# A transformer of four layers on one core: experts, their combination and the next normalisation in one block

## The chip, the cores and the metric

One core of a Trainium2 chip runs the whole network in one launch. The metric is the device time of that launch in microseconds. Engines: TensorE (PE, its weight loads PEld), VectorE (DVE), ScalarE (ACT), GpSimd (POOL) and SyncE (SP), which only issues transfers here. A trailing q (POOLq, PEldq) is an engine's sequencer.

## The reference

`x` is 4 sequences of 512 tokens of width 256, and `ctx` has the same shape. Four layers; each adds a cross-attention and then a feed-forward part, both on a normalised `x` (mean taken off, divided by the standard deviation). The feed-forward parts of layers 0, 1 and 2 are mixtures of experts with two experts per token:

```python
x = x + L0_xattn(layernorm(x), ctx, ctx, mask, ...)       # 16 heads of 16
x = x + L0_ffn(layernorm(x), ...)     # small attention, then 8 experts 256-512-256, top 2
x = x + L1_xattn(layernorm(x), ctx, ctx, mask2, ...)      # 16 heads of 64, causal
x = x + L1_ffn(layernorm(x), ...)     # 8 experts 256-1024-256, top 2, capacity 256, + bias
x = x + L2_xattn(layernorm(x), ctx, ...)                  # similarity attention
x = x + L2_ffn(layernorm(x), ...)     # 16 gated experts 256-128-256, top 2, + a shared one
x = x + L3_xattn(layernorm(x), ctx, ...)                  # 16 heads of 16
x = x + L3_ffn(layernorm(x), ...)     # mixtures of 12 matrices
# of a mixture of experts:
y[token] = sum over its two experts k of wk[token, k] * expert_k(xn[token])
```

## The kernel before

Tokens lie in 16 tiles of 128 (`x[:, t, :]`, t = 0..15), four tiles to a sequence (a group). The program is a row of stages. Each stage is a block: every engine has its own instruction list in it, written out by hand and ordered by semaphores, and at the end of the block each engine drains and all meet at a barrier (the profile shows this as line 49). So nothing of a stage begins before all of the former is over, transfers excepted whose semaphore is waited for later. When more than 100 semaphores have been used, the exit of a stage clears them (lines 53 and 54).

A mixture of experts in layer 0 or 2 goes: the normalised rows are written to DRAM (`token_rows`), a router sorts the (token, expert) pairs into tiles of one expert each, `tile_experts` works through these tiles, and `combine` gathers. In `tile_experts` (40 tiles in L0, 48 in L2) GpSimd gathers the rows of a tile with an indirect DMA (in L2 they were gathered in the stage before), TensorE transposes them (line 1306), multiplies with `wa` of the tile's expert (`go_up`, line 1315), transposes the hidden values (1325) and multiplies with `wd` (`go_down`, 1334). The four steps are software-pipelined: in step s TensorE turns tile s, does `up` of s-2, turns the hidden values of s-4 and does `down` of s-6. The expert's number is a register of TensorE's sequencer, read from `expert_of` by `value_load` in `go_up` (line 1313) and once more in `go_down` (line 1332). ScalarE applies the activation and evicts the turned hidden values; VectorE evicts the turned rows, multiplies the gate (L2) and evicts the results, which GpSimd scatters to `token_results` with an indirect DMA per tile (line 1285). At the end GpSimd waits for all scatters (1297). Layer 1 has fixed capacity: `slot_experts` does one expert after the other on 256 slots for each of the two choices, with 64 indirect DMAs of GpSimd, its weights double-buffered by SyncE.

`combine` is a block by itself: SyncE loads the first-choice results and ScalarE's queue the second-choice ones, four transfers of 512 KB each (line 1429); VectorE adds the bias row where there is one (1447), then for each tile and each choice `x += y * wk` (1455). `layernorm` is the next block: VectorE takes statistics of all 16 tiles (112, 115, 117), ScalarE the square root (141), VectorE normalises all (121), TensorE transposes group by group (134), ScalarE evicts (149, or 151 with scale and bias). SyncE meanwhile issues what the caller hands over as `ahead` (104): in L3 the six weight loads and four of the context.

`project_rows` has such a list too (line 830). The one before the L0 experts loads the expert weights (16 transfers of 512 KB) and, last, the transposed context `cT` for L1 and L2; the next block loads the scale and bias of its normalisation (102).

## Time and profile before

| what | value |
|---|---|
| median of 3 runs | 3075.6 us (3071.35 to 3077.15) |
| profiled execution | 3074.45 us, of which span 3072.7 us |
| PE / PEld busy | 2483.3 us (81%) / 1568.0 us (51%) |
| DVE / ACT / POOL busy | 1533.6 (50%) / 926.3 (30%) / 526.4 us (17%) |
| granted TensorE clock, mean | 0.89 |
| DMA | 185.19 MB, mean 60 GB/s |

The span is the time from the first to the last instruction of the program. Busy shares are averages over all stages, with different limits in each; "idle before" in a row is the time for which that engine had nothing to do ahead of the row, with what ended it.

### The profile page before, as it was taken

Reading aid. Unit: us, or ns where it says so; the run is one execution under the profiler, and the core shown is the slowest. Engines: PE = TensorE matmul, PEld = TensorE weight load, DVE = VectorE, ACT = ScalarE, POOL = GpSimd, SP = SyncE. Lnnn points to the kernel's source line nnn. Section 1 sums busy time; section 2 is a strip of 40 time slices with the busy share of each in tenths; the row PEclk is TensorE's granted clock in tenths of the full one; section 3 lists DMA queues with packets and bytes.
Section 4 is the critical chain, followed back from the end, with each engine's and each line's share of the span. In section 5 each row is a group of like instructions: output and inputs, shape, how many; then the busy total and the mean of one; then the engine's idle time right before and its main releaser. Section 6 shows DMA issues by size and latency. Waiting matters only on the chain. (4 is left out here: it accounts for less than half of the span.)

```text
span 3072.7 us, 35948 instructions
## 1 busy us (share of the span) xinstructions
PE 2483.3 (81%) x11453; PEld 1568.0 (51%) x11480; DVE 1533.6 (50%) x4483; ACT 926.3 (30%) x2136; POOL 526.4 (17%) x652
## 2 busy tenths in 40 slices
PE   6899963579439999999669948686984799689999
PEld 3334441446325566565546635373652233368888
DVE  5277755532455555556321043425445687465455
ACT  3256631122135544545211102101112477300100
POOL 3022200034102222222022210004242311000000
PEclk9899986689759999999779978787997899889899
DMA  6532100412220000000213320002514522000001
GB/s 227 171 85 69 45 6 5 168 54 64 76 105 1 1 1 1 1 1 1 83 41 117 118 82 1 16 28 72 127 58 158 160 80 69 18 13 18 18 18 35
DMA packets 157855, 185.19 MB, mean 60 GB/s; under 512 B 19156, under 2 KB 133984, under 8 KB 157020
## 3 DMA queue, kind: packets, MB, share of 16 engines
q1 hardware_dynamic: 136728, 136.37, 14.2%
q0 software_dynamic: 14176, 40.08, 4.1%
q10 hardware_dynamic: 6768, 6.45, 0.6%
q8 instruction: 97, 1.59, 0.2%
q14 instruction: 86, 0.70, 0.1%
HBM read 137.70 MB, written 45.14 MB: 60 GB/s over the span
## 5 line engine op out<-in xcount | busy, mean ns | idle before, releaser
L1991 POOL TENSOR_SCALAR L1a_prob<-L1a_prob,L1a_rec 128x128 f32<-128x128 f32 (+3 forms) x128 | 143.2, 1119 | 528.2 <-DVE L1a_rec L1915 519.2
L543 DVE CUSTOM_DVE_ANT_0 L0at_junk<-L0at_sq,L_neg_q 128x512 bf16<-128x512 f32 x256 | 167.8, 688 | 80.6 <-PE L0at_sq L440 80.5
L1895 DVE CUSTOM_DVE_ANT_0 L1a_prob<-L1a_sq,L1x_am 128x128 f32<-128x128 f32 (+3 forms) x256 | 112.7, 486 | 152.6 <-PE L1a_sq L1775 152.6
L539 DVE TENSOR_REDUCE L3at_rowmax<-L3at_sq 128x1 f32<-128x512 f32 x256 | 161.3, 683 | 53.2 <-PE L3at_sq L440 52.4
L2397 PE MATMUL L3fm_pp<-L3f_w,L3f_xnT 128*128 128x256 f32 x768 | 168.9, 381 | 0.0
L2397 PE MATMUL L3fm_pp<-L3f_w,L3fm_hT 128*128 128x256 f32 x768 | 168.8, 384 | 0.0
L2005 ACT ACTIVATE L1a_prob<-L1a_prob,L1a_neg 128x128 f32<-128x128 f32 (+3 forms) x256 | 140.1, 550 | 89.0 <-DVE L1a_en L1905 89.0
L590 ACT ACTIVATE L0at_prob<-L0at_sk 128x512 f32<-128x512 f32 x256 | 139.2, 599 | 65.7 <-PE L0at_sk L467 55.8
L2397 PEld LDWEIGHTS L3fm_pp<-L3f_w,L3fm_hT 128*128 128x128 f32 x768 | 147.9, 193 | 21.1 <-issue 0.6
L2397 PEld LDWEIGHTS L3fm_pp<-L3f_w,L3f_xnT 128*128 128x128 f32 x768 | 145.8, 191 | 19.4
L590 ACT ACTIVATE L3at_prob<-L3at_sk 128x512 f32<-128x512 f32 x256 | 134.6, 603 | 45.7 <-PE L3at_sk L464 45.1
L2469 DVE SCALAR_TENSOR_TENSOR x<-L3fm_pp,L3f_wts,x 128x256 f32<-128x256 f32 x192 | 92.9, 484 | 75.9 <-PE L3fm_pp L2397 75.9
L2023 ACT ACTIVATE L1a_probT<-L1a_tp 128x512 f32<-128x512 f32 (+3 forms) x256 | 98.1, 435 | 96.0 <-PE L1a_tp L1790 91.4
L2463 DVE SCALAR_TENSOR_TENSOR L3f_h<-L3fm_pp,L3f_wts,L3f_h 128x256 f32<-128x256 f32 x176 | 85.1, 484 | 69.5 <-PE L3fm_pp L2397 69.5
L1537 PE MATMUL L1fe_up<-L1fe_xT,L1f_wa 128*128 128x512 f32 x256 | 113.4, 602 | 1.7 <-DVE L1fe_xT L1578 0.9
L1549 PE MATMUL L1fe_down<-L1f_wd,L1fe_hT 128*128 128x256 f32 x512 | 111.7, 379 | 0.0
L1790 PE MATMUL L1a_tp<-ident,L1a_prob 128*128 128x128 f32 x640 | 103.6, 288 | 8.2 <-DVE L1a_prob L1925 4.1
L440 PE MATMUL L3at_sq<-L3at_ks,L3at_qs 96*128 96x512 bf16 x256 | 90.7, 404 | 16.7 <-DMA L3at_ks<-k_parts 16.5
L1549 PEld LDWEIGHTS L1fe_down<-L1f_wd,L1fe_hT 128*128 128x128 f32 x512 | 96.9, 190 | 13.3 <-issue 0.5
L141 ACT ACT_TABLE_LOAD x9 | 11.5, 1283 | 303.3 <-PEq L49 303.3
L1412 POOL DMA_INDIRECT L2f_xr<-token_rows,L2f_token_at x48 | 45.4, 946 | 320.6 <-POOLq L49 306.3
L464 PE MATMUL L0at_sk<-L0at_qs,L0at_ks 108*128 108x512 bf16 x256 | 98.2, 384 | 1.9 <-POOL L0at_qs L644 0.3
(549 smaller groups left out, 4929.1 us busy)
## 6 DMA issues: line engine op xcount, KB each, us to landing
L1f_wa<-in_L_w SPq DMA_DIRECT2D x8, 1024.0 KB, 9.2
L1f_wd<-in_L_w SPq DMA_DIRECT2D x8, 1024.0 KB, 6.0
L0at_qs<-q_parts SPq DMA_DIRECT2D x96, 64.0 KB, 2.4
L0at_ks<-k_parts SPq DMA_DIRECT2D x96, 64.0 KB, 2.4
L3at_qs<-q_parts SPq DMA_DIRECT2D x96, 64.0 KB, 2.3
L3at_ks<-k_parts SPq DMA_DIRECT2D x96, 64.0 KB, 2.3
L3f_w<-in_L_W SPq DMA_DIRECT2D x24, 256.0 KB, 2.7
v_padded<-L0pj_vt POOLq DMA_DIRECT2D x16, 256.0 KB, 3.4
```

The lines of the kernel that those rows point to most:

```text
L464: last = nc.tensor.matmul(sk[k % NS][:, :], ks[0:KR + MR, n % R, h, t * P:(t + 1) * P], qs[0:KR + MR, n % R, h, :], start=True, stop=(mask ...
L539: ins = nc.vector.tensor_reduce(dst, sq[k % NS][:, :], AX.X, ALU.max)
L543: ins = nc.vector.tensor_tensor_reduce(junk[:, k % 2, :], sq[k % NS][:, :], masks["neg_q"][:, (n // NG) * QT + t, :], 1.0, 3.0 * BIG, ALU. ...
L590: nc.scalar.activation(prob[:, u // GH, u % GH, i, :], sk[k % NS][:, :], ACT.Exp).then_inc(s_exp, 1)
L1537: last = nc.tensor.matmul(up[k % NU][:, :], wa[:, e % 2, c, f * P:(f + 1) * P], xT[:, e % 2, c, :], start=(c == 0), stop=(c == DC - 1))
L1549: last = nc.tensor.matmul(down[m % 4][:, :], hT[:, e % 2, f, i * P:(i + 1) * P], wd[:, e % 2, f, :], start=(f == 0), stop=(f == FT - 1))
L1790: last = nc.tensor.transpose(tp[j % 2][:, r * P:(r + 1) * P], prob[:, n % 2, h, at:at + P], ident[:, :])
L1895: nc.vector.tensor_tensor_reduce(prob[:, n % 2, h, tri_at(t)], sq[h][:, AT[t]:AT[t] + (t + 1) * P], am[:, n // NP, tri_at(t)], 1.0, 3.0 * BIG,
L1991: ins = nc.gpsimd.tensor_scalar(u, u, rec[:, 1, t:t + 1], None, ALU.mult)
L2005: nc.scalar.activation(u, u, ACT.Exp, bias=neg[:, n % 2, h, t:t + 1], accum_out=tot[:, n % 2, h, t:t + 1])
L2023: nc.scalar.activation(probT[:, h, t, t * P:S], tp[i % 2][:, t * P:S], ACT.Identity).then_inc(s_ta, 1)
L2397: last = nc.tensor.matmul(pp[n % RP][:, :], src[:, c, t * P:(t + 1) * P], w[:, k % RW, c, :], start=(c == 0), stop=(c == DC - 1))
```

## The change

`combine` and the `layernorm` after it go into the block of the experts, as a class `Collect` whose parts are appended to the engines' lists. SyncE and ScalarE's queue wait for the scatters and load the results, into the experts' weight buffers (L0, L1) or the gathered rows (L2). ScalarE scales the first choice by its weight, GpSimd adds it to `x`, VectorE adds the second choice with one multiply-add per tile, takes the statistics and normalises, group by group; TensorE transposes into the two `up` banks, ScalarE evicts (`scaled(g)` scales four tiles of a group, `turned(g)` evicts two banks to `xnT`). GpSimd no longer waits for the scatters. In `tile_experts` TensorE looks the expert number up once per tile, right after the `up` of the tile before, and keeps it for `down`. The bias additions of L1 go into the expert loop. One buffer each for `xn`, `xnT` and `cT` lives through the whole program; two later loads of the context disappear. L3's weights are loaded by `load`, a block with nothing else in it, which no longer waits for them.

```diff
@@ tile_experts
-        up = [st.ps(f"up{i}", [P, F]) for i in range(2)]
+        up = [st.ps(f"up{i}", [P, S]) for i in range(2)]
+        collect = Collect(st, ys, *after, ident, up)
+        def all_put(queue):
+            for i in range(RY):
+                queue.wait_ge(s_st[i], 16 * ((N - i + RY - 1) // RY))
@@ sync
+            all_put(sp)
+            collect.load(sp, 0)
@@ gpsimd
-            for i in range(RY):
-                pool.wait_ge(s_st[i], 16 * ((N - i + RY - 1) // RY))
+            collect.first(nc, pool)
@@ tensor: go_up and go_down
-                e = pe.value_load(expert_of[0:1, j:j + 1], min_val=0, max_val=E - 1)
+                e = expert[j]
...
-                e = pe.value_load(expert_of[0:1, j:j + 1], min_val=0, max_val=E - 1)
+                e = expert.pop(j)
@@ tensor: loop
+            look_up(0)
             for s in range(N + DOWN):
...
                 if UP <= s < N + UP:
                     go_up(s - UP)
+                    if s - UP + 1 < N:
+                        look_up(s - UP + 1)
                 if HIDDEN <= s < N + HIDDEN:
                     turn_hidden(s - HIDDEN)
...
+            pe.wait_ge(s_h, N)
+            collect.tensor(nc, pe)
@@ scalar
+            all_put(act)
+            collect.load(act, 1)
+            collect.scalar(nc, act)
@@ vector
+            collect.vector(nc, dve)
@@ in place of combine
+class Collect:
+    def load(self, queue, k):
+        for g in range(B):
+            queue.dma_start(self.y[k][:, g * QT:(g + 1) * QT, :], rows(self.ys[k * T + g * S:k * T + (g + 1) * S, :])
+                            ).then_inc(self.s_y[k][g], 16)
+    def first(self, nc, pool):
+        for t in range(NT):
+            pool.wait_ge(self.s_scaled, t + 1)
+            nc.gpsimd.tensor_tensor(self.x[:, t, :], self.x[:, t, :], self.y[0][:, t, :], ALU.add).then_inc(self.s_first, 1)
+    def vector(self, nc, dve):
+        own = InOrder(dve, self.s_own)
+        def normalize(g):
+            r = slice(g * QT, (g + 1) * QT)
+            dve.wait_ge(self.s_std, g + 1)
+            own.after(nc.vector.reciprocal(self.rstd[:, r], self.std[:, r]))
+            for t in range(g * QT, (g + 1) * QT):
+                nc.vector.tensor_scalar(self.xn[:, t, :], self.x[:, t, :], self.mv[:, t, 0:1], self.rstd[:, t:t + 1],
+                                        ALU.subtract, ALU.mult).then_inc(self.s_norm, 1)
+        for g in range(B):
+            dve.wait_ge(self.s_y[1][g], 16)
+            for t in range(g * QT, (g + 1) * QT):
+                dve.wait_ge(self.s_first, t + 1)
+                nc.vector.scalar_tensor_tensor(self.x[:, t, :], self.y[1][:, t, :], self.wk[:, t, 1:2], self.x[:, t, :],
+                                               ALU.mult, ALU.add).then_inc(self.s_x, 1)
...
+            if g >= 1:
+                normalize(g - 1)
+        normalize(B - 1)
+    def tensor(self, nc, pe):
...
+    def scalar(self, nc, act):
...
+        scaled(0)
+        for g in range(B):
+            if g + 1 < B:
+                scaled(g + 1)
+            r = slice(g * QT, (g + 1) * QT)
+            act.wait_ge(self.s_var, g + 1)
+            nc.scalar.activation(self.std[:, r], self.ve[:, r], ACT.Sqrt).then_inc(self.s_std, 1)
+            if g >= 1:
+                turned(g - 1)
+        turned(B - 1)
@@ slot_experts: the same ends of the lists, and
+            sp.dma_start(vb[:, :], vec.partition_broadcast(P)).then_inc(s_vb, 16)
...
+                for t in range(2 * e, 2 * e + 2):
+                    nc.vector.tensor_tensor(x[:, t, :], x[:, t, :], vb[:, :], ALU.add).then_inc(s_vx, 1)
@@ load
-            for dst, src in pairs:
-                sp.dma_start(dst, src).then_inc(s_ld, 16)
-            sp.wait_ge(s_ld, 16 * len(pairs))
+            for dst, src, done in pairs:
+                sp.dma_start(dst, src).then_inc(done, 16)
@@ network
+        norm = sb("norm", [P, 2, NT * D])
+        xn = norm[:, 0, :].rearrange("p (t d) -> p t d", t=NT)
+        xnT = norm[:, 1, :].rearrange("p (c n) -> p c n", c=DC)
+        cT = sb("cT", [P, DC, T])
@@ xattn16 (L0 and L3)
+                    if masked:
+                        ahead += [(cT[:, :, g * S:(g + 1) * S], cols(a["ctxT"][:, g * S:(g + 1) * S]), s_ctx)
+                                  for g in range(B)]
+                        layernorm(nc, name + "ln", x, xn, xnT, ident, None, s_x, s_known, ahead)
+                    else:
+                        load(nc, name + "ld", ahead)
@@ L0
-            project_rows(nc, "L0f4", xnT, a["L0_proj"], residual, [(dst, src, s_we) for dst, src in loads] +
-                         [(cT[:, :, :], cols(a["ctxT"]), s_ct)])
+                project_rows(nc, "L0f4", xnT, a["L0_proj"], residual, [(dst, src, s_we) for dst, src in loads])
```

## Rows read from the trace of the kernel before

**Rows 1.** Timeline, join after the L1 experts (start us, us, engine, line, operation [idle before])

```profile
1800.54 0.97 POOL L1503 DMA_INDIRECT token_results<-L1fe_y,L1f_result_at  x1 [2.48 <-DVE L1fe_y L1586]
...
1814.30 5.45 DVE L1447 TENSOR_TENSOR x<-x,L1fc_vb 128x256 f32<-128x256 f32 x16 [14.04 <-DMA L1fc_vb<-in_L_bias]
1819.67 14.74 DVE L1455 SCALAR_TENSOR_TENSOR x<-L1fc_y,L1f_wk,x 128x256 f32<-128x256 f32 x32
...
1834.74 5.32 DVE L112 BATCH_NORM_STATS2 L2ln_stats<-x 128x6 f32<-128x256 f32 x16 [0.32 <-PEq L49]
...
1842.04 5.26 DVE L121 TENSOR_SCALAR L2y_xn<-x,L2ln_mv,L2ln_rstd 128x256 f32<-128x256 f32 x16
...
1849.99 0.34 SPq L2068 DMA_DIRECT2D L2s_w<-in_L_wsim  x1
```

**Rows 2.** Block ends on GpSimd, and its gathers in L2 (min/median/max ns, starts us)

```profile
L49 POOLq DRAIN  x2: 40/3312/6585, 807.7 to 814.4; - x2
...
L49 POOLq DRAIN  x2: 34/2657/5280, 1803.2 to 1808.6; - x2
...
L49 POOLq DRAIN  x1: 3978/3978/3978, 2316.2 to 2316.2; - x1
...
L49 POOLq DRAIN  x1: 28111/28111/28111, 2152.5 to 2152.5; - x1
...
L1412 POOL DMA_INDIRECT L2f_xr<-token_rows,L2f_token_at x48: 942/946/980, 2107.8 to 2166.6; - x48
```

**Rows 3.** L2 tile loop: the lookups from 2210 to 2300, then a late `down`

```profile
L1313 PEldq TENSOR_LOAD <-L2f_expert_of x39: 297/502/556, 2209.9 to 2299.2; - x39
...
L1332 PEldq TENSOR_LOAD <-L2f_expert_of x38: 297/302/311, 2211.1 to 2298.2; - x38
...
2309.82 0.30 PEld L1334 LDWEIGHTS L2fe_down<-L2f_wd,L2fe_hT 128*128 128x128 f32 x2 [0.71 <-issue]
```

**Rows 4.** Timeline, one `down` of eight matmuls in the L0 tile loop

```profile
725.25 1.89 PE L1334 MATMUL L0fe_down<-L0f_wd,L0fe_hT 128*128 x8
```

**Rows 5.** Timeline, join after the L0 experts

```profile
814.47 2.53 SPq L1429 DMA_DIRECT2D L0fc_y<-token_results  x4
...
820.09 14.76 DVE L1455 SCALAR_TENSOR_TENSOR x<-L0fc_y,L0f_wk,x 128x256 f32<-128x256 f32 x32 [15.38 <-DMA L0fc_y<-token_results]
...
850.19 0.35 SPq L1624 DMA_DIRECT2D L1m_later<-in_c_later  x1
```

**Rows 6.** Groups by form: what one operation costs (busy us, mean ns)

```profile
L652 POOL TENSOR_TENSOR L0at_share<-L_vmasked,L0at_em 128x272 f32<-128x272 f32 x16 | 10.5, 659 | 15.8 <-ACT L0at_em L608 15.8
...
L1991 POOL TENSOR_SCALAR L1a_prob<-L1a_prob,L1a_rec 128x256 f32<-128x256 f32 x32 | 33.9, 1059 | 3.0
...
L2023 ACT ACTIVATE L1a_probT<-L1a_tp 128x256 f32<-128x256 f32 x64 | 24.4, 381 | 5.6 <-PE L1a_tp L1790 1.0
```

**Rows 7.** Timeline, normalisation and start of L3's projections

```profile
2342.54 0.37 SPq L104 DMA_DIRECT2D L3a_wq<-in_L_wq  x1
...
2344.96 0.43 SPq L104 DMA_DIRECT2D L3a_bv<-in_L_bv  x1
...
2355.86 2.06 ACT L149 ACTIVATE L3a_xnT<-L3ln_tp 128x512 f32<-128x512 f32 x4 [0.16 <-PE L3ln_tp L134]
...
2361.07 0.75 DVE L217 TENSOR_SCALAR L3pj_full<-L3pj_pj,L3a_bqk 128x512 f32<-128x512 f32 x1
```

**Rows 8.** Landing of the broadcast row L3wo_bb; clearing of semaphores after the L2 experts

```profile
DMA to landing us min/median/max: 3.0/3.0/3.0
...
L53 POOLq EVENT_SEMAPHORE_RANGE_CLEAR  x3: 134/175/413, 2320.6 to 2321.4; - x3
```

**Rows 9.** Timeline, stages ahead of the L0 experts

```profile
573.64 1.42 SPq L830 DMA_DIRECT2D later_cT<-in_ctxT  x1
...
584.24 5.79 PE L134 MATMUL L0f_tp<-ident,L0f_xn 128*128 128x128 f32 x32 [12.74 <-DVE L0f_xn L121]
...
586.48 5.46 ACT L151 ACTIVATE L0f_xnT<-L0f_tp,L0f_wb 128x512 f32<-128x512 f32 x8 [3.99 <-DMA L0f_wb<-in_L_ln2b]
```

More of the change, by code:

```diff
@@ L1461, in slot_experts @@
+def slot_experts(nc, name, xd, written, ys, at, buffers, w1, w2, func, ident, vec, after, later=()):
     E, _, F = w1.shape
@@ L1486, in _ @@
                 sp.dma_start(dst, src).then_inc(done, 16)
+            all_put(sp)
+            collect.load(sp, 0)
         @block.gpsimd
@@ L1512, in _ @@
                 put(e)
-            for i in range(2):
-                pool.wait_ge(s_st[i], 16 * QT * (E // 2))
+            pool.wait_ge(s_vx, NT)
+            collect.first(nc, pool)
         @block.tensor
@@ L1569, in _ @@
                 nc.scalar.activation(hT[:, e % 2, f, :], up[k % NU][:, :], func).then_inc(s_h, 1)
+            all_put(act)
+            collect.load(act, 1)
+            collect.scalar(nc, act)
         @block.vector
@@ L1594, in _ @@
             done(E - 1)
+            collect.vector(nc, dve)
 HB = 64
```

201 lines of the change are left out of this document (102 added, 99 removed).

## The prediction, written before the changed kernel was run

> **What bounds the kernel now.** First the page: TensorE is busy for four fifths of the span, and the chain of waits that ended last explains only the last eighth of it. There is no single bound; the layers run one after another, so I read the timeline stretch by stretch at the places the diff touches. These are three joins (end of a mixture of experts, its combination, the next normalisation), the two tile loops, and two changes of loads.
>
> At a join TensorE does nothing. In L1 the last scatter of results starts at 1800.54 and TensorE's next real stage begins at 1849.99 [rows 1]: about 49 us, in series. GpSimd first spends 5.28 us on a DRAIN at the end of the block [rows 2], then the results are loaded, then VectorE alone adds the bias (5.45), does 32 multiply-adds (14.74), and the statistics and normalisation. The DRAINs after L0 (6.585) and L2 (3.978) are the same thing. They go with the number of indirect DMAs in the block: 80, 64 and 48, so 82, 83 and 83 ns each. Every one of them begins when all scatters have landed, so data that could be loaded lies waiting for it.
>
> In the tile loops TensorE's own instruction stream matters. In L2 the tile period is (2299.2-2209.9)/38 = 2.35 us [rows 3]. A 256-column matmul streams at (1.89-0.38)/7 = 0.216 us [rows 4]; a tile has 6 of these and 3 transposes of half the columns, an estimate of 1.6 us. So 0.7 us of each tile is not matmul. A tile of L0 has 8 of them, 4 of double length and 6 transposes: 8x0.216+4x0.43+6x0.108 = 4.1 us, more than any lookup beside it, and the lookup is hidden there.
>
> **The change part by part.** *The loads start before the DRAIN.* SyncE and ScalarE now wait for the scatters themselves. In L0 they can start near the DRAIN's start, 807.7, in place of 814.47 [rows 2, 5]; I take 807.6. In L1 near 1803.1, in L2 near 2316.1. The DRAIN moves to the end of the new block, where GpSimd is done some 9 us before the last eviction (below): hidden if it keeps its 82 ns per DMA, which is 6.6 us. Bound from the other side: beside VectorE and with transfers in flight the DRAIN of the 48 gathers lasted 28.1 us from 2152.5, 13.1 of it behind the last gather [rows 2]. Those gathers had not been waited for, unlike the scatters here, so I take the lower end; the upper (0.27 us per DMA, 80 DMAs, 21.8 us) would leave 12 us exposed in L0, 8 in L1, 4 in L2.
>
> *The join itself.* First results arrive 5.6 us after the first issue (814.47 to 820.09 [rows 5]), limited by 4 MB in flight; the same now (1 us to either side if the first of eight lands otherwise). Call it A. Before, from A to the next stage: 850.19-820.09 = 30.1 us [rows 5]. After, VectorE has 16 multiply-adds instead of 32. The first tile needs a scaling on ScalarE (128x256 took 0.38) and an addition on GpSimd. No 128x256 addition of GpSimd is shown: a 128x272 one took 0.66, a 128x256 tensor_scalar 1.06 [rows 6]; I take 0.66, the same operation. So VectorE starts at A+1.2, is paced by GpSimd at 0.7 per tile, and is done with group 0 at A+3.8. A group's statistics: 1.33 (5.32/16 each [rows 1]) plus aggregates and three hand-overs; the stretch from statistics to normalisation was 7.30 for all tiles, so 2.0 per group. Groups 1 to 3 take 4x0.46 (14.74/32) + 2.0 + normalising the previous group 4x0.33 and a reciprocal, 1.6: 5.4 each, 16.3. The last normalisation with its square root in series 1.9, then transposes and evictions 2.2 as before, boundary 0.3. Sum A+26.5. The ScalarE order (scale ahead, square root, evict) is not late: group 3 is scaled by A+15, GpSimd has added it by A+17, VectorE wants it at A+16.6. Upper bound with additions of 1.06: +2.4 per join.
>
> L0: next stage at 807.6+5.6+26.5 = 839.7 against 850.19: **10.5**.
> L1: the 16 bias additions (5.45) and their vector, which landed only at 1814.3 [rows 1], go under the expert loop, where VectorE mostly waits for matmuls. 1803.1+5.6+26.5 = 1835.2 against 1849.99: **14.8**.
> L2: evictions end at 2316.1+5.6+26.2 = 2347.9. Here the change loses a cover: the six weight loads of L3 were issued under the normalisation (2342.54 to 2345.39 [rows 7]); now they are alone in `load`. Last issue +2.4, a broadcast row lands in 3.0 [rows 8], TensorE's first products 2.0 after, so the first L3pj_full at +7.9 or 2355.9, against 2361.07 [rows 7]: 5.2. Between DRAIN and loads stood a clearing of semaphores, 2320.6 to past 2321.4 [rows 8], about 1.3 us. It will happen at some other exit, so I subtract it: **3.9**; 1.3 more or less if one clearing falls away or is added. The four context loads of L3 vanish at no price, the weights being last.
>
> *Stages before the L0 experts.* The issue of the 2 MB context load held SyncE from 573.64 to 575.06 after the expert weights [rows 9]. The stage ends 1.4 earlier. The next stage's scale and bias stood behind that load, and ScalarE waited for them until 586.48. Its first four transposes had begun at 584.24 and take about 1.2, so 1.1 of that wait goes. Together **2.5**.
>
> *One lookup per tile.* With nothing to cover it, a `down` of two matmuls cost 0.30+0.71 = 1.01 us, and the 0.71 was idle before its weights [rows 3]; in the last rows of the loop only `down` is left. That is one lookup: TENSOR_LOAD 0.30, register operations, an assertion. Each tile has two, the one for `up` with a load of 0.50. The period of 2.35 is thus 0.7+0.9 of lookup and about 0.75 of waits and address registers, all serial in the sequencer. One lookup removed leaves 1.65, the matmul stream asks for 1.6; the remaining lookup now follows `up`, whose products (0.87) cover it. They will not interlock perfectly: 1.75 taken. Bounds: 2.15 (the period if only a hidden part goes) to 1.62. Over 48 tiles with a slow beginning and three short last tiles: 0.6x46 = **28**; bounds 10 and 34. In L0: nothing, since the sequencer is ahead there; bounds a loss or gain of 0.05 per tile, 2 us.
>
> Shared buffers themselves: no instruction, nothing.
>
> Sum: 10.5+14.8+3.9+2.5+28 = 59.7. The profiled execution took 3074.45 (span 3072.7), 1.15 below the median 3075.6; so 3014.8 in its terms, about 3016 as a median.
>
> **A rule against it.** VectorE's 32 multiply-adds ran in 14.74 us with GpSimd idle [rows 1]; no row shows both at once on such operands. The Trainium skill, page "SBUF — State Buffer", section "Who interferes with whom", says that a Vector instruction with two SBUF inputs and a GpSimd one that reads SBUF exclude each other for the whole instruction. Exactly these pairs meet in the new join. By the rule these pairs go one after the other, which is the mechanism of the third rival, priced there from rows.
>
> **Rivals.**
> 1. *Most of a lookup is free.* The L2 period stays near 2.15 because a register load (0.30 to 0.56 [rows 3]) is lengthened by something that a second load doesn't cause and that stays. For it: that spread. Against: the last tiles, where a lookup is bare. Gain 10 instead of 28: 3034.
> 2. *The DRAIN comes out at the end of the join*, 12+8+4 = 24 us as above, half of it likely: 3028 to 3040.
> 3. *VectorE and GpSimd wait for each other* in the join. Group 0 pays 0.66+0.48 per tile instead of 0.7 (1.8 us), other groups two collisions: 3 us a join, 9 in all: 3025.
> 4. *Slower.* The DRAIN's steps are locked out by VectorE's work one for one (0.48 us each, the length of a multiply-add): 38, 31 and 23 us, beginning at A+17, so 29, 22 and 14 exposed, 65 in all: the gains of 60 turn into a loss of 5, or 3081. It decides from about 0.46 us per DMA (exposures of 60 in all); the profile's worst is 0.27.
>
> **Chances.** Forecast (3005 to 3021) 0.50; rival 1 0.17, rival 2 0.13, rival 3 0.14, slower 0.03, something else 0.03. Range for 8 in 10: 3000 to 3040; its lower end is both terms at their better bound (34 for the lookups, joins 3 us shorter each). A measurement tells 0.2%, 6 us: faster 0.95, same 0.02, slower 0.03.
>
> **What will show it.** Right: first loads of results at most 0.5 us after the last scatter landed; GpSimd's additions of 0.6 to 0.7; join from A to the next stage 26 to 27; L2 tile period 1.65 to 1.85, L0's still 4.1; DRAIN of 4 to 7 us inside the join. Wrong: a period above 2.1; a GpSimd DRAIN that ends after ScalarE's last eviction; multiply-adds stretched to 0.8 or more beside GpSimd; L3's first product more than 8 us behind the last eviction.

## The result, and the profile after

The changed kernel takes 3024.05 us (median of 4 runs, 3021.46 to 3024.71) where the kernel before, on the same chip, takes 3073.47 (3068.14 to 3077.15): a ratio of 0.9839, 95% interval 0.9822 to 0.9856. That is 49 us faster. The forecast was 3016, its range 3000 to 3040.

The head of the page of the kernel after (busy us, share of the span, number of instructions; then the granted clock in 40 slices):

```profile
span 3019.7 us, 35730 instructions
...
PE 2470.8 (82%) x11480; PEld 1571.6 (52%) x11480; DVE 1522.5 (50%) x4453; ACT 950.0 (31%) x2193; POOL 563.2 (19%) x700
...
PEclk9889986679859999999869987786997899889999
```

The averages show little here: the span is 53.0 us shorter and no engine's busy time moved by more than 37 us. GpSimd and ScalarE took on work (526 to 563 us and 926 to 950), but the gain is waiting that went away, and it has to be looked up at its places.

**The tile loop of layer 2.** Lookups from 2187 to 2252 in the kernel after (min/median/max ns, first and last start), then the busy time in a stretch of the loop, then one tile and a half of its timeline (start us, us). They answer [rows 3].

```profile
L1310 PEldq TENSOR_LOAD <-L2f_expert_of x40: 296/300/310, 2187.9 to 2250.9; - x40
```

```profile
core 0: us, PE busy (x) PEld busy (x) DVE busy (x) ACT busy (x) POOL busy (x), PEclk, DMA share, GB/s
2190.00:2250.00 60.00, 60.00 (x333) 50.71 (x332) 34.98 (x111) 16.49 (x74) 33.62 (x35) 1.00 0.22 76
```

```profile
2220.28 0.38 PE L1317 MATMUL L2fe_tp<-ident,L2f_xr 128*128 128x128 f32 x2
2220.50 1.03 PE L1326 MATMUL L2fe_up<-L2f_wa,L2fe_xT 128*128 x4
2221.37 0.27 PE L1336 MATMUL L2fe_th<-ident,L2fe_h 128*128 128x128 f32 x1
2221.48 0.60 PE L1345 MATMUL L2fe_down<-L2f_wd,L2fe_hT 128*128 x2
2221.91 0.38 PE L1317 MATMUL L2fe_tp<-ident,L2f_xr 128*128 128x128 f32 x2
```

The period is (2250.9-2187.9)/39 = 1.62 us, against 2.35 before. TensorE is busy in all 60 of 60 us (its ends are modelled); no gap is left between the matmuls. The load of the `up` lookup fell from a median of 0.50 to 0.30 us. The last scatter of the block, before and after:

```profile
2313.53 0.97 POOL L1285 DMA_INDIRECT token_results<-L2fe_y,L2f_result_at  x1 [0.30 <-DMA token_results<-L2fe_y,L2f_result_at]
```

```profile
2267.71 0.96 POOL L1292 DMA_INDIRECT token_results<-L2fe_y,L2f_result_at  x1 [0.30 <-issue]
```

From the block's start to this scatter the experts of layer 2 now take 2267.71-2179.70 = 88.0 us; before it was 2313.53-2195.86 = 117.7. That is **29.7 us** of the 53. A clearing of semaphores of 1.3 us now stands at the start of this block; before it stood in the join behind it [rows 8]. So the loop itself gained 31.0 us, and the join owes 1.3 us of its gain to the clearing that left it.

**The join after layer 0's experts** (timeline of the kernel after, VectorE, ScalarE, GpSimd and SyncE; start us, us, and idle time before it). It answers [rows 5].

```profile
801.03 0.97 POOL L1292 DMA_INDIRECT token_results<-L0fe_y,L0h_result_at  x1 [0.76 <-DVE L0fe_y L1421]
803.51 2.67 SPq L1455 DMA_DIRECT2D L0h_wa<-token_results  x4
...
808.59 1.71 ACT L1515 ACTIVATE L0h_wa<-L0h_wa,L0h_wk 128x256 f32<-128x256 f32 x4 [12.85 <-DMA L0h_wa<-token_results]
809.18 6.23 POOL L1461 TENSOR_TENSOR x<-x,L0h_wa 128x256 f32<-128x256 f32 x8 [7.18 <-ACT L0h_wa L1515]
810.02 3.44 DVE L1478 SCALAR_TENSOR_TENSOR x<-L0h_wa,L0h_wk,x 128x256 f32<-128x256 f32 x4 [9.27 <-POOL x L1461]
...
815.35 2.67 DVE L1478 SCALAR_TENSOR_TENSOR x<-L0h_wa,L0h_wk,x 128x256 f32<-128x256 f32 x4
...
821.37 1.67 DVE L1478 SCALAR_TENSOR_TENSOR x<-L0h_wa,L0h_wk,x 128x256 f32<-128x256 f32 x4
...
824.64 2.87 POOL L1461 TENSOR_TENSOR x<-x,L0h_wa 128x256 f32<-128x256 f32 x4 [5.35 <-ACT L0h_wa L1515]
824.79 0.60 DVE L1488 TENSOR_SCALAR L0fe_c_ve<-L0fe_c_mv 128x4 f32<-128x4 f32 x1
825.51 2.47 DVE L1471 TENSOR_SCALAR norm<-x,L0fe_c_mv,L0fe_c_rstd 128x256 f32<-128x256 f32 x4
...
831.61 1.38 DVE L1471 TENSOR_SCALAR norm<-x,L0fe_c_mv,L0fe_c_rstd 128x256 f32<-128x256 f32 x4
...
836.91 0.60 ACT L1509 ACTIVATE norm<-L0fe_up 128x512 f32<-128x512 f32 x1 [0.26 <-PE L0fe_up L1501]
...
838.08 0.35 SPq L1714 DMA_DIRECT2D L1m_later<-in_c_later  x1
```

The last scatter of the kernel before, and the ends of the join in layer 1 of the kernel after:

```profile
804.98 0.97 POOL L1285 DMA_INDIRECT token_results<-L0fe_y,L0f_result_at  x1 [0.76 <-DVE L0fe_y L1402]
```

```profile
1789.52 0.97 POOL L1585 DMA_INDIRECT token_results<-L1fe_y,L1f_result_at  x1 [2.49 <-DVE L1fe_y L1672]
...
1825.68 0.34 SPq L2157 DMA_DIRECT2D L2s_w<-in_L_wsim  x1
```

From the last scatter's start to the next stage it is 37.05 us now (801.03 to 838.08) and was 45.2 (804.98 to 850.19): 8.2 less. In layer 1, 1789.52 to 1825.68 is 36.2 against 49.45: 13.3 less. In layer 2, counted to the first L3pj_full, 2267.71 to 2313.95 is 46.2 against 47.5: 1.3 less. Look at one operation at two places: four multiply-adds on VectorE take 3.44 or 2.67 us while GpSimd adds (3.53 and 2.13 in layer 1), and 1.67 when it doesn't; four normalisations 2.47 and 1.38.

**GpSimd's DRAIN at the blocks' ends** (kernel after, min/median/max ns, first and last start), which answers [rows 2]:

```profile
L49 POOLq DRAIN  x2: 41/4184/8328, 825.8 to 837.7; - x2
...
L49 POOLq DRAIN  x2: 41/3533/7025, 1813.7 to 1825.7; - x2
...
L49 POOLq DRAIN  x2: 41/2879/5717, 2292.7 to 2304.5; - x2
```

They end at 834.1, 1820.7 and 2298.5, each 3 to 6 us ahead of ScalarE's last eviction (837.5 in layer 0). They are hidden.

**The books.** Loop of layer 2, 29.7; joins 8.2, 13.3 and 1.3; loop of layer 0 from block start to last scatter (173.4 to 172.1) 1.3; the two stages ahead of it, 22.67 to 21.29 and 16.74 to 16.40, 1.7. Together 55.5. The span fell by 53.0. The other 2.5 is the sum over all stages whose code did not change, which went both ways; the largest are layer 1's router 3.0 longer, similarity 2.6 longer, layer 2's shared expert 2.6 longer, its normalisation and router 2.4 longer; layer 3's last mixture 3.7 shorter, its attention 2.3 shorter. Whether the change did that is asked of the experiments below.

### The profile page after: what moved, and what is told of

It reads as the page before. It is cut to its first block and busy times, and to the rows that moved or that the text cites. A ratio compares the mean times of both kernels' runs of the same rounds, so it can differ in the third digit from the quotient of the medians.

```text
span 3019.7 us, 35730 instructions
## 1 busy us (share of the span) xinstructions
PE 2470.8 (82%) x11480; PEld 1571.6 (52%) x11480; DVE 1522.5 (50%) x4453; ACT 950.0 (31%) x2193; POOL 563.2 (19%) x700
## 5 line engine op out<-in xcount | busy, mean ns | idle before, releaser
L2486 PE MATMUL L3fm_pp<-L3f_w,norm 128*128 128x256 f32 x768 | 168.5, 380 | 0.0
L2486 PEld LDWEIGHTS L3fm_pp<-L3f_w,norm 128*128 128x128 f32 x768 | 145.4, 191 | 19.4
L2112 ACT ACTIVATE L1a_probT<-L1a_tp 128x512 f32<-128x512 f32 (+3 forms) x256 | 98.2, 435 | 96.1 <-PE L1a_tp L1879 91.5
L2552 DVE SCALAR_TENSOR_TENSOR norm<-L3fm_pp,L3f_wts,norm 128x256 f32<-128x256 f32 x176 | 85.1, 483 | 69.5 <-PE L3fm_pp L2486 69.5
L440 PE MATMUL L3at_sq<-L3at_ks,L3at_qs 96*128 96x512 bf16 x256 | 90.3, 402 | 17.0 <-DMA L3at_ks<-k_parts 16.7
L1631 PEld LDWEIGHTS L1fe_down<-L1f_wd,L1fe_hT 128*128 128x128 f32 x512 | 96.8, 190 | 13.3 <-issue 0.5
L440 PE MATMUL L0at_sq<-L0at_ks,L0at_qs 96*128 96x512 bf16 x256 | 89.9, 401 | 10.6 <-DMA L0at_ks<-k_parts 10.5
```

Of the source, the lines that this page charges most:

```text
L440: nc.tensor.matmul(sq[k % NS][:, :], qs[0:KR, n % R, h, t * P:(t + 1) * P], ks[0:KR, n % R, h, :], start=True, stop=True).then_inc(s_sq, 1)
L1631: last = nc.tensor.matmul(down[m % 4][:, :], hT[:, e % 2, f, i * P:(i + 1) * P], wd[:, e % 2, f, :], start=(f == 0), stop=(f == FT - 1))
L2486: last = nc.tensor.matmul(pp[n % RP][:, :], src[:, c, t * P:(t + 1) * P], w[:, k % RW, c, :], start=(c == 0), stop=(c == DC - 1))
```

## Experiments

Theory after the result: the gain is (a) the second lookup, (b) the loads of results being issued ahead of GpSimd's DRAIN, (c) the joint join, less (d) what VectorE and GpSimd lose to each other and (e) the loads of layer 3 that lost their cover. Rivals stand in each expectation.

### Two, one, none and three lookups

Two again, with nothing else undone:

```diff
@@ go_up and go_down of the changed kernel
-                e = expert[j]
+                e = pe.value_load(expert_of[0:1, j:j + 1], min_val=0, max_val=E - 1)
...
-                e = expert.pop(j)
+                e = pe.value_load(expert_of[0:1, j:j + 1], min_val=0, max_val=E - 1)
@@ loop
-                    if s - UP + 1 < N:
-                        look_up(s - UP + 1)
```

> The changed kernel (3024.05 us) with the expert number looked up twice for each tile again, at the up and at the down product, and nothing else of the change undone. Theory (the second lookup is what the tile loop of layer 2 paid for): the period of that loop goes from 1.63 us back to between 2.1 and 2.35 us, its TENSOR_LOADs to medians of 0.3 and 0.5 us, and the time to 3053 us (3047 to 3059), 28 to 34 us of it in the layer 2 experts; the loop of layer 0 (period about 4.1 us) moves by less than 2 us. Rival (the loop became faster through something else of the change, such as the shared buffers or the block without GpSimd's waits): the time stays within 5 us of 3024.

Measured: 3054.06 us, ratio to the kernel before 0.9931 (0.9915 to 0.9948); 30.0 more than the changed kernel. The layer 2 block grew from 124.8 to 152.9 us, by 28.1. The stretch of its loop (columns as above) shows TensorE waiting again, 2.85 of 40 us by the modelled ends, and the period is 2.29 us:

```profile
2200.00:2240.00 40.00, 37.15 (x164) 25.09 (x163) 18.74 (x54) 8.02 (x36) 16.97 (x19) 1.00 0.18 60
```

Two lookups a tile let 164 matmuls pass in 40 us; with one it is 223. Theory (a) holds, the rival is out. One expectation missed: the load of the `up` lookup has a median of 0.33 us here and not 0.5 (its longest took 0.56), so a longer load does not make up the price of the second lookup.

The reverse, on the kernel before:

```diff
@@ kernel before
+            look_up(0)
             for s in range(N + DOWN):
...
                     go_up(s - UP)
+                    if s - UP + 1 < N:
+                        look_up(s - UP + 1)
```

> The kernel before the change (3073.5 us) with the one edit that each tile's expert number is read once, behind the up product of the tile ahead, and kept for the down product. Theory (the lookup's gain is independent of the rest; undone in the changed kernel it cost 30 us): 3044 us (3040 to 3049), the period of the layer 2 tile loop from 2.34 to 1.63 to 1.70 us. Rival (part of the loop's gain needs the other parts of the change, for the loop before was slower, 2.34 us, than the changed kernel with two lookups, 2.28): 3050 to 3058, period 1.8 to 1.95.

Measured: 3046.93 us, ratio 0.9909 (0.9893 to 0.9926), 26.5 us gained; period from 2.35 to 1.61. The lookup's gain doesn't need the rest of the change. In layer 0 the time from the block's start to the last scatter stays (173.35 and 173.24 us).

Does its place matter?

```diff
@@ go_up of the changed kernel
-                e = expert[j]
+                e = expert[j] = pe.value_load(expert_of[0:1, j:j + 1], min_val=0, max_val=E - 1)
@@ loop
-                    if s - UP + 1 < N:
-                        look_up(s - UP + 1)
```

> The changed kernel with one lookup for each tile, but read just ahead of the up product that uses it instead of one tile earlier behind the previous up product. Theory (the number of lookups counts, and what follows a lookup in TensorE's queue pays for it wherever it stands): 3024 to 3030, period of the layer 2 loop 1.63 to 1.75 us. Rival (the gain needs the place too: a lookup ahead of its own product stands bare, 0.3 to 0.5 us in each of 48 tiles): 3038 to 3050, period 1.95 to 2.15 us.

Measured: 3031.88 us, ratio 0.9862 (0.9845 to 0.9878), 7.8 more than the changed kernel by the medians and outside what I expected of the theory. But in the layer 2 block only 3.2 us were added, at a period of 1.70 against 1.62, as expected; 1.7 came in the layer 0 block, and the rest lies in stages that no edit touched. So the place is worth some 0.07 us a tile, the number ten times that.

The dose. None, and three. The kernel without any leaves the lookup out altogether: tile j takes expert `j % E`, fixed in the program, so the products are the same in number and shape but the experts' results are not the reference's. Three:

```diff
@@ turn_hidden of the kernel with two lookups
                 last.then_inc(s_th, 1)
+                pe.value_load(expert_of[0:1, j:j + 1], min_val=0, max_val=E - 1)
```

> The changed kernel without any lookup in the tile loops: tile j takes expert j modulo their number, fixed in the program, so that the loops' products are the same in number and shape but the experts' outputs are not the reference's. Theory (with one lookup for each tile the layer 2 loop is already bound by the products themselves, 1.63 us, and the first lookup is free): 3022 us (3019 to 3026), period 1.60 to 1.63 us. Rival (every lookup has its price, about 0.3 us of TensorE's queue or more, so that the first costs as the second did): 3010 us or less, period below 1.4 us.

> The changed kernel with three lookups for each tile: ahead of the up product, ahead of the down product, and one more behind the transposes of the hidden row whose value nobody uses. Theory (from the second on, a lookup adds its whole price to TensorE's queue, 0.65 us a tile as the second did): period 2.28 to between 2.8 and 3.0 us, 25 to 35 us more than with two (3054), 3084 us (3079 to 3090). Rival (the second was dear through its place between product and product, and not as one more lookup): under 15 us more, 3055 to 3069, period below 2.6.

Measured: 3024.32 us without any, 3082.77 with three, ratio 1.0029 (1.0017 to 1.0041). The stretch of the loop, first without lookup, then with three:

```profile
2190.00:2250.00 60.00, 60.00 (x334) 50.68 (x333) 35.12 (x111) 16.44 (x74) 35.38 (x37) 1.00 0.23 80
```

```profile
2200.00:2300.00 100.00, 73.86 (x311) 47.95 (x309) 35.87 (x104) 15.59 (x70) 32.60 (x34) 1.00 0.14 47
```

Periods with 0, 1, 2, 3 lookups: 1.63, 1.62, 2.29, 2.91 us; the first two are one value, read over different tiles. The first lookup is free in the running loop, because the products take 1.62 anyway; the second and the third cost 0.67 and 0.62. Taking 0.62 off three times leaves 1.05 us a tile for the rest of TensorE's instruction list (an estimate), so a first lookup still fits under the products and a second doesn't. The first one does cost something where the loop fills: without it the last scatter of layer 2 comes 85.4 us after the block's start instead of 88.0, and all of that difference is there by the tenth tile (the fixed number also makes the weights' addresses constants, which this run doesn't separate). The times of the whole kernels, 3024.32 and 3024.05, hide it, as layer 3's last mixture, an untouched stage, took 359.1 us in one profile and 355.6 in the other. In layer 0, whose tiles have more products, the period is 4.10 us with two, one and three lookups and without any, as it was in the kernel before.

### The boundary between experts and collecting

The same `Collect`, in a block of its own behind the experts' block, whose GpSimd waits for the scatters as before:

```diff
+def collected(nc, name, ys, after, ident):
+    with Stage(nc, name) as st:
+        banks = [st.ps(f"up{i}", [P, S]) for i in range(2)]
+        collect = Collect(st, ys, *after, ident, banks)
+        block = st.block()
...
@@ gpsimd of the experts' block
-            collect.first(nc, pool)
+            all_put(pool)
```

> The changed kernel with the collecting in a block of its own behind each of the three expert blocks: GpSimd waits for the scatters at the end of the experts' block as before the change and its DRAIN stands bare again, the loads of the results come behind the boundary; the arrangement on all engines is kept. Theory (the boundary is worth GpSimd's DRAIN of 6.6, 5.3 and 4.0 us, and about 0.5 us of boundary each, and the all-engine arrangement the rest): 3041 us (3037 to 3045), the loads issued 6.5 to 7.5, 5.5 to 6 and 4 to 5 us after the last scatter instead of at it. Rival (the joins' gain is the arrangement alone, as the DRAIN overlapped something else): 3024 to 3029.

Measured: 3038.56 us, ratio 0.9881 (0.9865 to 0.9898), 14.5 more than the changed kernel. GpSimd's DRAINs and the loads of the results of this kernel, layer 0:

```profile
L49 POOLq DRAIN  x3: 41/1780/6585, 804.8 to 845.0; - x3
```

```profile
802.09 0.97 POOL L1289 DMA_INDIRECT token_results<-L0fe_y,L0h_result_at  x1 [0.76 <-DVE L0fe_y L1413]
...
811.59 0.93 SPq L1448 DMA_DIRECT2D L0h_wa<-token_results  x2
```

The loads are issued 9.5 us after the last scatter's start instead of 2.5; in layers 1 and 2 8.1 and 6.9. That is 7.0, 5.7 and 4.4 us later, 17.1 in all, and the three joins with their loops are 6.2, 6.7 and 4.1 us longer. So (b) is worth 15 us by the medians and 17 by the three places. What is left of the gain with the boundary in place is (c): experts, combination and normalisation of layer 0 took 218.5 us before and take 215.0 here, those of layer 1 299.2 and 292.5; 5.45 us of the latter had been the bias additions. The DRAIN also comes apart here: 6.585 us bare for 80 scatters and gathers, to the digit that of the kernel before [rows 2], and 1.780 in the block in which GpSimd has done only 16 additions. In the changed kernel the two stand in one: 6.585+1.78 = 8.37, measured 8.328.

### VectorE and GpSimd side by side

```diff
@@ Collect: both choices on VectorE; scaled() and first() are gone
-            for t in range(g * QT, (g + 1) * QT):
-                dve.wait_ge(self.s_first, t + 1)
-                nc.vector.scalar_tensor_tensor(self.x[:, t, :], self.y[1][:, t, :], self.wk[:, t, 1:2], self.x[:, t, :],
...
+            for k in range(2):
+                for t in range(g * QT, (g + 1) * QT):
+                    dve.wait_ge(self.s_first, t + 1) if k else None
+                    nc.vector.scalar_tensor_tensor(self.x[:, t, :], self.y[k][:, t, :], self.wk[:, t, k:k + 1], ...
```

> The changed kernel with both multiply-adds of the collecting on VectorE, nothing on GpSimd and no scaling on ScalarE. Theory (VectorE's and GpSimd's operations stretch each other: multiply-adds of 0.67 to 0.86 us beside GpSimd against 0.41 alone, four normalisations 2.47 against 1.38): all multiply-adds take 0.41, every group of four normalisations 1.4, and a join changes by -1 to +2 us, so that the time is 3027 us (3021 to 3030). Rival (the operations beside GpSimd were only waiting for its sums, or for memory for another reason, and its help is real): 16 more multiply-adds of 0.41 us on the path of each join less 1.1 us at its start, +5 us for each, 3040 us (3036 to 3044), and the normalisations of the second group still take 2.4 us.

Measured: 3026.40 us, ratio 0.9840 (0.9824 to 0.9857), 2.35 more than the changed kernel. Timeline, VectorE in the layer 0 join: the multiply-adds of groups 0 and 2, and between them the normalisation of group 0:

```profile
811.54 3.26 DVE L1479 SCALAR_TENSOR_TENSOR x<-L0h_wa,L0h_wk,x 128x256 f32<-128x256 f32 x8 [8.59 <-DMA L0h_wa<-token_results]
...
821.95 1.38 DVE L1470 TENSOR_SCALAR norm<-x,L0fe_c_mv,L0fe_c_rstd 128x256 f32<-128x256 f32 x4
823.24 3.25 DVE L1479 SCALAR_TENSOR_TENSOR x<-L0h_wa,L0h_wk,x 128x256 f32<-128x256 f32 x8
```

Eight multiply-adds now take 3.26 us, less than group 0's four took beside GpSimd (3.44), and each group of normalisations 1.38. A join is only 1.3 us longer (1.0, 1.5 and 1.4 in the three layers, from the last scatter to the block's end), though VectorE has 16 operations of 0.41, 6.5 us, more. Of the help that GpSimd and ScalarE gave, 1.3 of 6.5 us arrived. The 2.35 us between the medians are within what single runs of the two kernels spread over; the places tell more.

Then the work that has no partner to collide with: the normalisation of groups 0 to 2 on ScalarE.

```diff
@@ Collect.scalar, on top of the last kernel
+        def normalized(g):
+            act.wait_ge(self.s_shift, g + 1)
+            for t in range(g * QT, (g + 1) * QT):
+                nc.scalar.activation(self.xn[:, t, :], self.x[:, t, :], ACT.Identity, bias=self.shift[:, t:t + 1],
+                                     scale=self.rstd[:, t:t + 1]).then_inc(self.s_norm, 1)
```

> The kernel with both multiply-adds on VectorE (3026.4 us), and the normalisation of the first three groups moved from VectorE to ScalarE (x times the rate plus a shift that VectorE works out for four columns at once); the last group stays on VectorE. Theory (VectorE alone sets the join's length: 26.5 us from its first multiply-add to its last normalisation, of which 1.5 us for each of these three groups go and 0.35 come): 3.0 to 3.5 us less for each join than with both on VectorE, about 1.8 less than in the changed kernel; 3017 us (3014 to 3020). Rival (ScalarE's operations beside VectorE stretch as GpSimd's did, or the chain through square root, rate and shift holds the transposes back): no better than the changed kernel, 3024 to 3027, the multiply-adds above 0.45 us.

Measured: 3015.96 us, ratio 0.9805 (0.9785 to 0.9824), 8 less than the changed kernel. Against the kernel with both multiply-adds on VectorE the joins are 3.3, 3.3 and 3.8 us shorter; against the changed kernel 2.2, 1.8 and 2.4, which is 6.4 of the 8. Layer 2's join, a group of VectorE with ScalarE beside it:

```profile
2273.77 3.25 DVE L1488 SCALAR_TENSOR_TENSOR x<-L2f_xr,L2f_wk,x 128x256 f32<-128x256 f32 x8
...
2277.22 1.40 DVE L1494 BATCH_NORM_STATS2 L2fe_c_stats<-x 128x6 f32<-128x256 f32 x4
2277.34 2.07 ACT L1525 ACTIVATE norm<-x,L2fe_c_shift,L2fe_c_rstd 128x256 f32<-128x256 f32 x4 [3.24 <-DVE L2fe_c_shift L1479]
...
2279.14 3.25 DVE L1488 SCALAR_TENSOR_TENSOR x<-L2f_xr,L2f_wk,x 128x256 f32<-128x256 f32 x8
```

ScalarE's 2.07 us beside it lengthen nothing on VectorE (3.25 and 1.40, as alone). A group takes 5.4 us.

### The loads of layer 3

```diff
@@ sync of tile_experts, layer 2: wq, wk, wv, bq, bk, bv of layer 3 into the dead buffer crow
+            for dst, src, done in later:
+                sp.dma_start(dst, src).then_inc(done, 16)
             all_put(sp)
@@ xattn16, layer 3
-                        load(nc, name + "ld", ahead)
```

> The changed kernel with layer 3's projection weights and biases (six loads) issued at the start of the layer 2 experts' block, into a buffer that is free by then; the block that only issued these loads is gone. Theory (the loads stand bare after the join: a block of 3.26 us with its boundary, and 2.3 us from the next block's start to the first product): that block goes and the first product comes 0.5 us after its block's start, 3019 us (3017 to 3021), all of it between the layer 2 join and layer 3's attention. Rival (TensorE starts at half clock either way and ScalarE, VectorE or the output's transfers set that stage's length): the block of 3.26 us alone, 3021 to 3023; or nothing, 3024.

Measured: 3015.87 us, ratio 0.9809 (0.9793 to 0.9826), 8.2 less than the changed kernel. Timeline of the start of layer 3, the kernel after first, then this one:

```profile
2307.01 0.43 SPq L2589 DMA_DIRECT2D L3a_bv<-in_L_bv  x1
...
2310.06 3.74 PE L195 MATMUL L3pj_pj<-norm,L3a_wq 128*128 128x512 f32 x4 [6.38 <-DMA L3a_bv<-in_L_bv]
...
2313.95 0.75 DVE L217 TENSOR_SCALAR L3pj_full<-L3pj_pj,L3a_bqk 128x512 f32<-128x512 f32 x1 [3.61 <-PE L3pj_pj L195]
```

```profile
2304.40 0.60 ACT L1511 ACTIVATE norm<-L2fe_up 128x512 f32<-128x512 f32 x1 [0.26 <-PE L2fe_up L1503]
2305.45 1.96 PE L195 MATMUL L3pj_pj<-norm,later_crow 128*128 128x512 f32 x4 [1.09 <-PEq L49]
...
2307.79 0.75 DVE L217 TENSOR_SCALAR L3pj_full<-L3pj_pj,later_crow 128x512 f32<-128x512 f32 x1
```

Last eviction to first L3pj_full: 9.6 us (2304.3 to 2313.95) becomes 2.8. The two stages were 3.26+52.93 us and are one of 49.10, 7.1 less, 2 more than I expected: while TensorE waited for the loads its granted clock had gone to 0.50 (1.2 GHz), so the first four products took 3.74 us instead of 1.96 as well. The stretch of the kernel after (us, PE busy, granted clock, DMA share, GB/s):

```profile
2307.00:2311.00 4.00, 0.94 (x1) 0.50 0.48 151
```

In both kernels most of the join runs at 0.50 and the clock reaches 1.00 with its last transposes (1.00 from 2304 to 2306 in the kernel after); without the wait behind them it stays there.

Is it idleness in the join that gives layer 3's projection and the similarity stage behind layer 1 their low clock at the start? Products that nobody uses, into a bank that is free by then, keep TensorE busy in the join:

```diff
@@ Collect.tensor, layers 1 and 2
             if c == 0:
+                for i in range(45 if g == 0 else 6):
+                    nc.tensor.matmul(bank[:, :], self.ident[:, :], src[:, 0, 0:D], start=True, stop=True)
                 pe.wait_ge(self.s_norm, QT * (g + 1))
```

> The changed kernel with products without use (45 of 128x256 ahead of the first group's transposes and 6 ahead of each later one, into a bank that is free by then) on TensorE in the joins of layers 1 and 2. Theory (the stages behind these joins start at the lower clock, 1.2 GHz, because TensorE had little to do in the join: similarity 105.1 us against 102.4 before the change, the first four products of layer 3's projection 3.74 us against 1.95): granted clock 1.00 at the start of both stages, similarity back to 102.5 us, the projection 1.5 to 2 us shorter, the joins the same within 0.5 us; 3020 us (3017 to 3022). Rival (the idle engine isn't the cause, or the added products delay the transposes and spend clock elsewhere): 3024 to 3030, the similarity stage stays at 105 us.

Measured: 3022.26 us, ratio 0.9830 (0.9814 to 0.9847), no difference that can be told. Granted clock (third column) around the start of layer 3's projection in this kernel:

```profile
core 0: us, PE busy (x), PEclk, DMA share, GB/s
2298.00:2308.00 10.00, 5.71 (x34) 1.00 0.09 22
2308.00:2312.00 4.00, 0.35 (x1) 0.51 0.56 176
2312.00:2316.00 4.00, 4.00 (x9) 0.63 0.00 0
```

The join of layer 2 itself ran at 1.00, and was no shorter for it (the block took 124.7 us, against 124.8); the wait of 6.6 us for the loads behind it took the clock to 0.51 all the same, and the first four products took 3.60 us. Similarity stayed at 105.0 us. Its first products have one column each. The clock at the stage's start was 1.00 in the kernel before, 0.50 in the changed one and 1.00 again in this, and a microsecond or two into these products it was 0.50 in all three. My theory of the clock was wrong, for both stages; for layer 3 the cure is to have no wait, for similarity there was nothing to cure.

For the stages whose code did not change, this series is the answer. The similarity stage takes 105.8 us in the kernel before with one lookup, whose joins are untouched, and 104.8 to 106.7 in all the others, with 102.4 in the kernel before alone; layer 1's router takes 16.2 to 16.6 in four kernels (the one before, and those with two, three and no lookups) and 18.6 to 19.6 in the rest, the kernel before with one lookup among these; layer 2's shared expert 88.8 to 89.3 in four, 90.7 to 91.5 in the others, on both sides of every edit; layer 3's last mixture 355.5 to 355.7 or 359.1 to 359.6. So one profile decides nothing about 2 to 4 us in them, and the changed joins are not their cause. What makes them alternate stays open.

### Together

The kernel in which VectorE does both multiply-adds and ScalarE normalises, with the early loads of layer 3 and one edit more, for which layer 0's experts and layer 1 share a buffer (`twice`):

```diff
@@ sync of tile_experts, layer 0: the three loads of layer 1's masks, 1 MB each, join layer 3's
+            for dst, src, done in later:
+                sp.dma_start(dst, src).then_inc(done, 16)
```

> The changed kernel with four further edits together: both multiply-adds on VectorE, the normalisation of the first three groups on ScalarE, layer 3's projection weights loaded in the layer 2 experts' block, and the three loads of layer 1's masks issued in the layer 0 experts' block into a buffer that is free by then. From the single runs: the first two edits gave 8 us (3016), the third 8 us (3016), and layer 1's mask stage waits 10 us for its loads in the changed kernel. Theory (the three places lie apart and add up): 2998 us (2994 to 3003), the mask stage 39 us instead of 48.7. Rival (the mask loads in the experts' block compete with that block's gathers and scatters, or a loss elsewhere eats the sum): over 3003 us.

Measured: 3003.12 us, ratio 0.9763 (0.9749 to 0.9776): 5 us above the sum of 2998 that I expected, and at the edge of the rival's range. The mask stage shrank from 48.7 to 38.1 us as expected, but layer 0's experts lost 5.4: the last scatter came 177.6 us after the block's start. The timeline of its start shows the loads ahead of the gathers in time, and TensorE waiting:

```profile
632.70 0.43 SPq L1280 DMA_DIRECT2D twice<-in_c_later  x1
633.04 0.98 POOL L1289 DMA_INDIRECT L0fe_xr<-token_rows,L0h_token_at  x1 [0.30 <-issue]
...
639.89 0.69 PE L1318 MATMUL L0fe_tp<-ident,L0fe_xr 128*128 128x128 f32 x2 [4.29 <-DMA L0fe_xr<-token_rows,L0h_token_at]
```

One more line, ahead of the loop over `later`:

```diff
+            sp.wait_ge(s_up, 12)
```

> The kernel with the four further edits (3003.1 us) and one line more: the early loads in the tile experts' blocks are issued once 12 tiles have had their up product, instead of at the block's start. Theory (the three mask loads of 1 MB each delayed the first gathers of layer 0's block: its second up product began 10.6 us after the block's start against 6.6 without them, and its last scatter 177.6 us after it against 172.2): the last scatter comes 172 to 173 us after the block's start again, the mask stage stays at 38 us, and the time is 2997.7 us (2995 to 3001). Rival (3 MB beside the gathers and scatters cost the same wherever they are issued): 3003 us, the last scatter 177 us after the block's start.

Measured: 3000.07 us, ratio 0.9752 (0.9739 to 0.9766), the last scatter 172.2 us after the block's start and the mask stage 38.1: the mechanism is as expected. In time its interval overlaps the last one's. It is 76 us faster than the kernel before and 24 faster than the change, by the medians.

## Why the prediction was right, and where it was not

The time lay in the range, 8 us above the forecast (3024 against 3016), but outside the 3005 to 3021 to which I had given one chance in two, and beside the 3025 of rival 3. Errors of both signs went into it: leaving the clearing of semaphores aside, the joins with layer 3's load gave 7.7 us less than forecast and the loops 4.3 more, so that the total is nearer than its parts. Of the signs I had named, the early loads, layer 0's period (4.10) and the hidden DRAIN held. The join from A (26 to 27 expected), GpSimd's additions (0.6 to 0.7), the length of the DRAIN in layer 0 (4 to 7) and the period in layer 2 (1.65 to 1.85) did not, and one sign of being wrong came: the multiply-adds of group 0, 0.86 us each beside GpSimd. The steps:

- **Loads ahead of the DRAIN.** Right. Loads 2.5 us after the last scatter's start in all three joins, and the DRAIN hidden. Rival 2 (it comes out at the end) and rival 4 (VectorE locks it out) are refuted: 8.3, 7.0 and 5.7 us instead of 6.6, 5.3 and 4.0. The extra 1.74 each is GpSimd's own additions, a term that the working lacked; it had cover.
- **The join from A to the next stage.** This step failed: 26.5 forecast, 29.5 in layer 0 (808.59 to 838.08) and 28.8 in layer 1 (1796.90 to 1825.68); in layer 2, to the last eviction's end, 26.2 forecast and 28.8 measured. Failed terms, by layer 0: GpSimd's additions came every 0.87 us where ScalarE and VectorE worked, not every 0.7; group 1's multiply-adds took 2.67 instead of 1.66; behind group 2's statistics the small `ve` addition and the normalisations of group 1 took 0.60+2.47 instead of 0.17+1.38. Together 0.7+1.0+1.5 = 3.2. This is rival 3, priced at 3 us a join: the mechanism that I gave a chance of 0.14 was the one at work in all three joins. A itself came 0.3 to 0.7 us sooner than 5.6.
- **Joins**: forecast 10.5 and 14.8, measured 8.2 and 13.3, the difference being that stretch.
- **Layer 2's join and layer 3's load**: forecast 5.2 for the stretch, measured 1.3. The join took 2.6 more; the first L3pj_full came 9.6 behind the last eviction instead of 7.9, which is the lower clock of the first four products, a term that I had not put in. The first product itself started 5.8 behind that eviction, so my sign of being wrong, 8 us, did not come. The clearing whose 1.3 us I had subtracted does come back elsewhere: it lies at the start of the layer 2 experts' block, at 2179.9, inside the 29.7 us of the loop. Another is new at 2634.3, and the one that stood at the program's very end, 3071.6, is gone, so there are four of them in both kernels.
- **Stages before the experts**: 1.4 and 1.1 forecast, 1.4 and 0.3 measured. ScalarE's first eviction came 1.2 us after the first transpose instead of 2.2 and was released by TensorE, as expected; but its eight evictions then took 6.13 us instead of 5.46. That fits a ScalarE that no longer works off a backlog and follows the transposes; no run isolates it.
- **One lookup a tile**: 28 forecast, 29.7 measured in layer 2, 31.0 without the clearing. The mechanism is shown by the dose. The size inside was off: I took the loop not to reach the product stream (1.75), and it did (1.62, my outer bound). From the tenth tile's `up` to the last one's the gain was 28.3 us, 0.75 a tile; the first ten tiles gained only 2.5 without the clearing, and behind the last `up` it was 0.2, as GpSimd's scatters, 1.27 us apart, now finish 4.1 us behind the last product instead of 2.3. Layer 0's loop became 1.3 us shorter, but this edit alone shortened it by 0.1 (173.35 to 173.24), and kernels with one lookup lie between 172.1 and 174.3 there; that this 1.3 is the lookup's is not shown. Rival 1 (most of a lookup is free) is refuted: the period fell to 1.62. That the first lookup costs nothing in the running loop has another reason, the products beside it.
- The distance: of 59.7 us forecast the two profiled executions show 53.0 (3074.45 to 3021.46), the medians 49 to 52. The joins and layer 3's load gave 22.8 instead of 30.5 (10.5+14.8+5.2), the two loops 31.0 (29.7+1.3) instead of 26.7 (28 less the clearing), the stages ahead 1.7 instead of 2.5, and the untouched stages took 2.5 in this profile.

The rule weighed ahead, the Trainium skill's page "SBUF — State Buffer", section "Who interferes with whom", agrees with the trace in kind, and further than I had used it. Beside GpSimd's additions the two-input multiply-add went from 0.41 to 0.67 and 0.86 us, the statistics (one input) stayed at 1.39 for four, and the normalisation, a `tensor_scalar` with one tile as input, still went from 1.38 to 2.47 for four. I had let the rule touch only the pairs of multiply-add and addition. The same section of the Trainium skill says that `tensor_scalar` can enter a mode that takes the shared ports as well, when its operands meet that mode's conditions; that the normalisation did so here is inferred from its stretch. The rule of this section of the Trainium skill that ScalarE waits for nobody agrees as well: each of ScalarE's 48 scalings took 0.49 to 0.51 us, whether GpSimd and VectorE worked beside it or not, and each of the 36 normalisations on ScalarE 0.58 to 0.60, with VectorE unchanged beside them. My prediction had the two exclude each other for the whole instruction; the Trainium skill's section says this of the two-port modes, and of an instruction with two inputs that it contends. In size the trace shows less than such an exclusion: an addition (0.72 where it lost nothing) and a multiply-add (0.41) one after the other would be 1.13 us a tile, and group 0 went at 0.87. The measurement decides; where in an instruction the two exclude each other no run here shows.

## What to carry to other kernels

Ask of a queue what else goes through it, and price a scalar lookup by the second one: on this loop, whose products take 1.62 us a tile, the first cost nothing once the loop was running and each further one 0.6 to 0.7. Loads that wait for a block's end wait for the slowest engine's DRAIN as well; let an idle engine wait for the data inside the block, and put the DRAIN beside work. Before work is given to a second engine, look whether the two can run side by side: 16 additions moved to GpSimd gave 1.3 us of 6.5 to a join, and three of four groups of normalisations moved to ScalarE gave 3.5 us a join, of the 4.1 that they had taken on VectorE. Look at what a change uncovers: layer 3's loads, bare after it, were worth 8 us, as much as the whole gain of layer 0's join.

## What the runs showed of the hardware that I had not expected

- GpSimd's DRAIN behind DMAs that have landed is a sum: 82 ns for each indirect DMA of the block (6.585 us for 80) and 1.78 us after 16 additions of 128x256; VectorE's work beside it adds nothing that shows. Where GpSimd neither waits for its scatters nor adds (both multiply-adds on VectorE), the DRAIN begins with the last scatters still on their way and takes 7.81, 6.50 and 8.24 us in the three blocks.
- A wait for loads of 6.6 us took TensorE's granted clock from 1.00 to 0.51 although the engine had been kept busy before, and the first four products behind it took 3.60 us against 1.96.
- 3 MB of plain loads issued at the same time as a block's first gathers delayed its products by 4 us and its end by 5.4; issued 12 tiles later they cost the block nothing.
